# Wide attentions with unfolded weights: split products for Q, K and V, scores and P V in 64x64 quadrants, transposed O projected a step later

## What was changed

The weights are not folded. Per pair of heads j and unit there is one key product (128 channels, 512 columns) and one query product; per step one value product of two halves of 256 columns. So a step has six matmuls of 512 and six of 256 columns. Scores become 16 matmuls of 64x64 weights and 64 columns, into two PSUM banks; P V becomes 16 matmuls of 64x64 weights and 64 columns that give O transposed, which ScalarE copies; four matmuls of 128x128 weights and 128 columns project it one step later. The scores of step n+2 are issued behind P V of step n, where they stood ahead of it. ScalarE still takes six copies of 128x512 a step. GpSimd splits the transposed rows as well (two more operations of 128x512 a group), ScalarE and VectorE split the weights before the first step, layer 3's norm is computed a group earlier, and y and y2 become one buffer.

```diff
+            def key_job(un, j, bank):
+                product3(c, jobs[bank], lhs, (ch[un.u][0:DC, :], cl[un.u][0:DC, :])).then_inc(k_full, 1)
+            def query_job(un, j, bank):
+                product3(c, jobs[bank], [a[:, at:at + P] for a in (qh, ql)], (hh[i], hl[i])).then_inc(q_full, 1)
+            def value_job(un, t, bank):
                 for e in range(2):
+                    last = product3(c, jobs[bank][:, e * NJ * DH:(e + 1) * NJ * DH], lhs, [v[0:DC, at:at + NJ * DH] for v in (wvh, wvl)])
             def scores(n, un, t):
-                for b in range(2):
-                    last = T.matmul(ps_s[b * S:b * S + S, :, :], hT[:, cols], keys, start=True, stop=True)
+                for j in range(NJ):
+                    for b in range(2):
+                        for e in range(2):
+                            rows, cols = slice(e * DH, e * DH + DH), slice(t * P + b * S, t * P + b * S + S)
+                            last = T.matmul(ps_s[b * S:b * S + S, (e ^ b) * NJ + j, :], qT[un.u][rows, j, cols], kT[un.u][rows, j, cols],
+                                            start=True, stop=True)
+            def attend(t):
+                for j in range(NJ):
+                    for b in range(2):
+                        for s in range(2):
+                            last = T.matmul(ps_o[e * DH:e * DH + DH, b, j, :], vp[t % 2][rows, e, j, :], ptT[rows, j, b * S:b * S + S],
+                                            start=True, stop=True)
+            def project(n, un, t):
+                te.wait_ge(ot_out, n + 1)
+                for j in range(NJ):
+                    last = T.matmul(acc[:, t, :], oT[:, j, :, :].rearrange("p b q -> p (b q)"), wo[:, un.p * NJ + j, :],
             def step(it, u, t, last):
                 ...
                     tr = T.transpose(ps_t[:, j, :], pn[t % 2][:, 2 * j:2 * j + 2, :], c.w["ident"][:, :])
                 tr.then_inc(pt_ready, 1)
-                    scores(n + 2, *two_on(un, t))
+                project(n - 1, ...)
                 te.wait_ge(pt_out, n + 1)
-                (P V of step n into acc)
+                attend(t)
+                scores(n + 2, *two_on(un, t))
                 if turns(u, t, last):
                     turn(...)
-                value_jobs(n + 1, *one_on(un, t))
-                for h in hs: key_job(target, h)
+                value_job(*one_on(un, t), t % 2)
+                key_job(target, j, 1 - t % 2)
+                te.wait_ge(v_done, n + 2)
+                query_job(target, j, t % 2)
         # scalar engine, step n
                 A.activation(ptT..., c.ps[:, 4, :], ACT.Copy).then_inc(pt_out, 1)
-                take_key (left over), take_values x2, probs(n + 2, t), take_key x2
+                take_query (left over)
+                act.wait_ge(o_ready, n + 1)
+                A.activation(oT.rearrange("p j b q -> p b j q"), ps_o, ACT.Copy).then_inc(ot_out, 1)
+                take_values x1, take_key x1, probs(n + 2, t)
```

More of the change, by code:

```diff
@@ L118, in setup @@
     c.w["l2_wvz"] = c.w["l2_wvz"][:, :, :]
-    for n in ("l3_wqT", "l3_wkT", "l3_wvT", "l3_wo"):
-        c.w[n] = c.w[n][:, :, :]
+    for n in ("l3_wq", "l3_wk", "l3_wv"):
+        c.w[n] = c.w[n][:, :]
+    c.w["l3_wo"] = c.w["l3_wo"][:, :, :]
     res("l2_bcol", [P, 3])
@@ L377, in by_twos, with by_twos_and_last @@
         body(n - 1, True)
+def by_twos_and_last(eng, n, body):
+    body(0, False)
+    if n > 3:
+        with eng.Fori(1, n - 2) as it:
+            body(it, False)
+    body(n - 2, False)
+    body(n - 1, True)
 def wide_attention(c, d, layer):
@@ L393, in wide_attention @@
     SW = S + 1 if null else S
+    WN = passes * 2 * NJ * DH
     pre = f"a{layer}_"
     scale = DH ** -0.5
-    wqT, wkT, wvT, wo = (c.w[f"l{layer}_w{n}"] for n in ("qT", "kT", "vT", "o"))
+    wq, wk, wv, wo = (c.w[f"l{layer}_w{n}"] for n in ("q", "k", "v", "o"))
     bias_row = {0: 0, 1: 1, 3: None}[layer]
@@ L412, in wide_attention @@
     vh, vl = [r([TG, 3, S]) for _ in range(2)], [r([TG, 3, S]) for _ in range(2)]
-    ah, al, wh, wl = (r([passes, 2, NJ, D]) for _ in range(4))
+    nhq = 1 if null else 2
+    hh, hl = [r([GT]) for _ in range(nhq)], [r([GT]) for _ in range(nhq)]
+    (kh, kl), (qh, ql), (wvh, wvl) = ((r([WN]), r([WN])) for _ in range(3))
     if masked:
@@ L453, in one_on, with slots_of, banks, null_turns @@
         return (un, t + 1) if t < TG - 1 else (un.next(), 0)
-    def pairs_of(ap, b):
+    def slots_of(ap, b):
         return ap.rearrange("p (j e) -> p j e", e=2)[:, :, ::1 - 2 * b]
+    def banks(ap):
+        return ap.rearrange("p (j s) -> p s j", s=2) if len(ap.shape) == 2 else ap.rearrange("p (j s) k -> p s j k", s=2)
     def turns(u, t, last):
-        return t == 1 and u == passes - 1 and not last if passes == 2 else t == 1 and not (last and u == 1)
+        return t == 1 and not last and (u == 0 or not null)
+    def null_turns(u, t, last):
+        return null and t == 1 and u == 1 and not last
     first = Unit(0, 0, passes)
+    second = first.next()
     with nc.Block() as block:
@@ L534, in _ @@
                 norm.rstd(pool, 0, r)
-            spread(first, 0), spread(first, 1)
-            split(first.next(), c.ctx01[:, 0 if null else 1, :])
+            pool.wait_ge(low, 1)
+            split(second, c.ctx01[:, 0 if null else 1, :])
+            spread(first, 0)
+            split_rows(0, 0)
+            spread(first, 1)
+            for r in range(norm.n):
+                norm.rstd(pool, 1, r)
             if not null:
-                norm.rstd(pool, 1), norm.bias(pool, 0)
-            spread(first.next(), 0), spread(first.next(), 1)
+                split_rows(1, 1)
+            spread(second, 0), spread(second, 1)
             scale_probs(0, first, 0)
             if not null:
-                norm.bias(pool, 1)
+                norm.bias(pool, 0), norm.bias(pool, 1)
             def body(it, last):
@@ L564, in body @@
                                 add(it - 1)
-                            if not last and u == 0 and t >= 2:
-                                norm.rstd(pool, it + 1, t - 2)
+                            if u == 1 and t < 2 and not (isinstance(it, int) and it >= c.ngroup - 2):
+                                norm.rstd(pool, it + 2, t)
                         elif not last:
@@ L611, in scores @@
+                last.then_inc(v_full, 1)
             def scores(n, un, t):
                 need(te, sub_ready, n)
-                for b in range(2):
-                    cols = slice(t * P + b * S, t * P + b * S + S)
-                    keys = kp[un.u].rearrange("p (j e) q -> p j e q", e=2)[:, :, ::1 - 2 * b, cols]
-                    last = T.matmul(ps_s[b * S:b * S + S, :, :], hT[:, cols], keys, start=True, stop=True)
-                last.then_inc(s_ready, 1)
[L619 to L627, removed]
-                                            start=True, stop=True)
-                    last.then_inc(fold_ready, 1)
-                    i += 1
@@ L631, in _ @@
-            te.wait_ge(low, 1)
[L632 to L636, removed]
+                te.sem_inc(scores_begun, 1)
+                for j in range(NJ):
[4 more added lines that the diff above has]
+                                            start=True, stop=True)
@@ new lines, in project @@
+            def project(n, un, t):
+                te.wait_ge(ot_out, n + 1)
+                if t == 0 and un.p == 0:
+                    need(te, acc_out if null else added, un.g)
+                for j in range(NJ):
+                    last = T.matmul(acc[:, t, :], oT[:, j, :, :].rearrange("p b q -> p (b q)"), wo[:, un.p * NJ + j, :],
+                                    start=(un.p == 0 and j == 0 and (t == 0 or not null)),
+                                    stop=(j == NJ - 1 and not null), skip_group_check=True)
+                if t == TG - 1 and un.p == passes - 1:
+                    if null:
+                        te.wait_ge(r0t_ready, un.g + 1)
+                        for tt in range(TG):
+                            for b in range(2):
+                                half, cols = slice(b * S, b * S + S), slice(tt * P + b * S, tt * P + b * S + S)
+                                last = T.matmul(acc[half, tt, :], r0T[0:2 * HP, cols], c.w["l3_nwo"][:, b, :],
+                                                start=False, stop=True, skip_group_check=True)
+                    last.then_inc(acc_ready, 1)
@@ new lines, in _ @@
+            te.wait_ge(low, 1)
+            te.wait_ge(w_low, passes)
+            for j in range(NJ):
+                if j >= 2:
+                    te.wait_ge(k_done, j - 1)
+                key_job(first, j, j % 2)
+            turn(0)
+            te.wait_ge(low, 2)
+            for j in range(2):
+                te.wait_ge(k_done, j + 3)
+                key_job(second, j, j)
+            te.wait_ge(hq_low, 1)
+            te.wait_ge(w_low, 2 * passes)
+            for j in range(NJ):
```

(159 more changed lines are left out.)

259 lines of the change are left out of this document (136 added, 123 removed).

## The computation

```python
def wide(x, context, mask, W_q, W_k, W_v, W_o):      # x (64, 128), context (64, 96)
    q = heads(x @ W_q)                               # 8 heads of 64 (16 in layer 3)
    k, v = heads(context @ W_k), heads(context @ W_v)
    sim = q @ k.T * 64 ** -0.5                       # layer 3: one more "null" key and value
    attn = softmax(where(mask, sim, -max))           # layer 1 has no mask
    return merge(attn @ v) @ W_o                     # layers 0, 1: + b_o; layer 3: layer norm
x = x + tanh(g) * wide(layernorm(x), ...)
```

## Where the time went without the edit

| | before |
|---|---|
| median of 3 runs | 3396.12 us |
| profiled execution: time / span | 3394.74 / 3391.8 us |
| busy over the span: PE, DVE, ACT, POOL | 92%, 68%, 45%, 35% |
| layer 0 attention, first scores to last P V | 63.0 to 424.2 us, 64 steps |
| layer 1 attention, first key product to last scores | 1058.1 to 1416.6 us, 64 steps |
| layer 3 attention, first to last scores | 2511.0 to 3278.7 us, 128 steps |
| busy in 1110 to 1420 us (310 us): PE, DVE, ACT, POOL | 301.9, 171.6, 184.3, 169.7 us |
| busy in 2510 to 3280 us (770 us): PE, DVE, ACT, POOL | 734.3, 592.0, 447.9, 454.1 us |
| scores in 2510 to 3290 us: L616, 512 matmul records | 138.1 us busy |
| transposes of the probabilities there: L666, 512 records | 78.6 us busy |

### Its profile

One profiled execution on the slowest core, in us unless ns is written; L12 is line 12 of the kernel. 1 busy time (PEld: TensorE's weight loads), 2 busy tenths in 40 slices (PEclk: granted clock), 3 DMA queues, 4 the chain that ended last, 5 costly groups with the idle time before them and its releaser, 6 DMA issues. The chain is left out here.

```text
span 3391.8 us, 72774 instructions
## 1 busy us (share of the span) xinstructions
PE 3133.1 (92%) x26178; PEld 2185.3 (64%) x26178; DVE 2316.1 (68%) x6095; ACT 1513.8 (45%) x2848; POOL 1170.9 (35%) x1376
## 2 busy tenths in 40 slices
PE   4999979999998999869997999999989999999978
PEld 3666625545546666646666888888866666666654
DVE  3766656566565555567777777777767787777766
ACT  2666512111113566536663333333345555555546
POOL 3555410000003555454440000000035565556554
PEclk9999979999999999989998999999999999999999
DMA  5000046656661000011102333333300000000001
GB/s 153 8 9 9 3 127 189 184 161 180 185 169 32 10 9 7 3 48 25 25 20 72 106 103 103 103 102 101 102 30 11 7 7 9 7 9 7 9 1 50
DMA packets 109791, 211.70 MB, mean 62 GB/s; under 512 B 18608, under 2 KB 29424, under 8 KB 109136
## 3 DMA queue, kind: packets, MB, share of 16 engines
q1 hardware_dynamic: 105232, 200.36, 20.1%
q10 hardware_dynamic: 4416, 9.59, 0.9%
HBM read 198.34 MB, written 5.77 MB: 60 GB/s over the span
## 5 line engine op out<-in xcount | busy, mean ns | idle before, releaser
L345 PE MATMUL ps<-parts 96*128 96x512 f32 (+1 forms) x1568 | 669.1, 427 | 13.3 <-DVE work L1813 7.1
L347 PE MATMUL ps<-parts 96*128 96x512 f32 (+1 forms) x1568 | 618.2, 394 | 0.0
L346 PE MATMUL ps<-parts 96*128 96x512 f32 (+1 forms) x1568 | 616.8, 393 | 0.0
L730 ACT ACTIVATE work<-ps 128x512 f32<-128x512 f32 x512 | 305.8, 597 | 394.4 <-PE ps L347 367.6
L315 POOL TENSOR_TENSOR rstd<-mv,eps 128x4 f32<-128x4 f32 x112 | 23.5, 210 | 1272.2 <-DVE mv L298 1272.1
L345 PEld LDWEIGHTS ps<-parts 96*128 96x128 f32 (+1 forms) x1568 | 296.8, 189 | 109.5 <-issue 44.5
L1766 ACT ACTIVATE work<-ps 128x512 f32<-128x512 f32 x272 | 163.0, 599 | 454.6 <-PE ps L347 454.4
L693 PEld LDWEIGHTS ps<-work 64*64 64x64 f32 x8192 | 221.7, 132 | 207.8 <-issue 207.8
L347 PEld LDWEIGHTS ps<-parts 96*128 96x128 f32 (+1 forms) x1568 | 296.0, 189 | 66.9
L839 DVE TENSOR_REDUCE work<-work 128x8 f32<-128x512 f32 (+1 forms) x256 | 175.6, 686 | 232.4 <-ACT work L742 232.0
L346 PEld LDWEIGHTS ps<-parts 96*128 96x128 f32 (+1 forms) x1568 | 297.8, 190 | 44.8
(11 more groups left out here) (304 smaller groups left out, 5588.0 us busy)
## 6 DMA issues: line engine op xcount, KB each, us to landing
work<-gate_rows SPq DMA_DIRECT2D x128, 512.0 KB, 5.5
work<-expert_rows SPq DMA_DIRECT2D x512, 128.0 KB, 2.9
work<-gate_rows SPq DMA_DIRECT2D x128, 256.0 KB, 7.7
work<-in_ctxT SPq DMA_DIRECT2D x72, 192.0 KB, 2.4
out<-x SPq DMA_DIRECT2D x16, 256.0 KB, 2.3
work<-work SPq DMA_DIRECT2D x224, 16.0 KB
work<-work SPq DMA_DIRECT2D x16, 128.0 KB, 3.2
early<-in_l0f_w ACTq DMA_DIRECT2D x1, 1536.0 KB, 13.4
```

What stands on the lines that cost most here:

```text
L345: T.matmul(out, lh, rh, start=True, stop=False)
L346: T.matmul(out, lh, rl, start=False, stop=False)
L347: return T.matmul(out, ll, rh, start=False, stop=True)
L730: A.activation(vp[t % 2][:, e, :, :].rearrange("p j c -> p (j c)"), ps_v[e], ACT.Copy).then_inc(v_done[e], 1)
```

## Measured

The kernel now needs 1.6% less time.

| | before | after |
|---|---|---|
| median | 3393.28 us (4 runs) | 3339.40 us (4 runs, 3334.95 to 3342.24) |
| ratio to before, 95% interval | | 0.984 (0.982 to 0.986) |
| profiled execution: span | 3391.8 us | 3332.9 us |
| busy: PE, DVE, ACT, POOL | 92%, 68%, 45%, 35% | 91%, 69%, 46%, 38% |
| mean step, layer 0 | 5.59 us | 5.19 us |

The kernel became 1.6% faster; 2.3% slower had been forecast. A mean step is the time from the first to the last P V of an attention, over 63 steps (127 in layer 3). The steps give back 25, 35 and 25 us; the starts of the attentions take 30 us of that away, 11.4 in layer 0, 13.4 in layer 1 and 5.6 in layer 3; what lies ahead of and between the attentions gives back some 4 us; 59 us are left, the difference of the spans.

A forecast was written before the change was run, and what follows sets the result against it. TensorE's sum was taken to set the step, with the new order adding a loop. Layer 0 +13 us, layer 1 +8 us, layer 3 +64 us less 10 us for overlap gave +75 us: 3470 us, range 3375 to 3545 us.

The forecast's parts named there:

- scores and P V: In each attention step, halving P V's columns should not help; scores and P V stay near 1.0 us each.
- The strongest way to the other side: Four quadrants take 64-column matmuls at about 15 ns a record; scores and P V 0.6 us each, kernel near 3310 us; faster 0.25.
- The loop: P V, next scores, shift, exponential, copy, next P V: 5.8 us in layer 0, 5.1 in layer 1, 6.5 in layer 3.
- The split products: Twelve 512-column matmuls a step (2.8 us) become six, plus six of half the columns: 2.1 us, saving 0.7 us.
- The projection: On TensorE in each step, it adds eight records of 133 ns, 1.0 us.
- The starts: The removed folds and the new weight splits were to about cancel.
- overlap: In layer 3, 10 us taken off the added 64 us for handovers that overlap.

## Looking back

### Why the prediction was wrong

**The main cause: scores and P V were priced at twice what they take.** The prediction held that 64x64 weights with 64 columns would go no faster than the 27 to 29 ns a record that other groups showed, so that scores and P V would stay near 1.0 us each a step. They took 0.58 and 0.51 us: 32 records, 16 to 18 ns from one to the next. This is the step that failed. The 29 ns came from matmuls with 128x64 weights and 16 columns, which fill half of the array, two quadrants; two such records at a time run side by side, and the trace has them in pairs, one pair every 58 ns. A 64x64 record fills one quadrant, and four run side by side: with 64 columns the trace has them in fours, 6 or 7 ns from one to the next, one four every 58 ns. So both kinds take 58 ns within their own part of the array, halved for the first and divided by four for the second. The order shows it: with the same matmuls issued so that one quadrant is finished before the next is used, 64 records took 2.62 us where they had taken 1.09, and the kernel 3671.9 us where it had taken 3339.4. The 27 ns of P V before the change was no floor either: it is what 128 columns take, 110 ns in each of four quadrants, and halving the columns brought that to 58 ns. The page "TensorEngine Tiling (Array Packing)" of the Trainium skill, section Tiling Modes, says that different tiles can load weights and multiply in parallel; by that rule the block could have been priced by the quadrant, and the trace agrees, with 17 ns a record over four quadrants against 41 ns when each quadrant was finished before the next.

**What that is worth.** With the scores alone issued twice, steps away from the ends of the loop body were 0.52 us longer in layer 1, 0.33 in layer 0 and 0.41 in layer 3: the block is on the path in full in layer 1 and for the most part in the others. Two blocks at half the forecast price are 0.9 us a step, over 256 steps at most some 230 us, against a distance between forecast and result of 131 us. Other terms gave part of it back.

**The strongest way to the other side was the right one.** The prediction gave it a quarter: four quadrants at about 15 ns a record, 0.6 us a block, 3310 us. The kernel took 3339.4 us with 16 to 18 ns a record. Its mechanism is what the runs showed; its number owes something to luck. 0.8 us off 256 steps is 205 us, and taken from the forecast of 3470 us that gives 3265 us and not 3310. The smaller saving on the products and the later starts, which it did not allow for, brought the measured time back near the number.

**The loop was real, and its size followed the blocks.** The prediction saw that the new order chains P V, scores of n+2, shift, exponential, copy and next P V, and that this would hold layer 3 most: forecast 6.5 us a step, measured 5.85. Two of its links were 0.9 us shorter together, which by the forecast's own sum leaves 5.6 us; the other 0.25 us was not traced. With the scores put ahead of P V again and nothing else changed, layer 3 fell to 5.54 us a step and the kernel to 3299.8 us. The order as made costs 40 us, all in layer 3.

**The split products saved 0.40 us a step, not 0.7.** Six matmuls of 256 columns go at 0.12 us, as estimated. But the query product waits for ScalarE's copy of the value product, whose PSUM bank it reuses: the pause before it is 0.15 us a step, and the first matmul behind it, like the first behind the scores, takes 0.1 us longer to the next one (0.34 us for 0.23, 0.22 us for 0.12). With the value product issued twice the kernel took 3502.1 us. 33 us of the 163 us more are stalls where layer 3's loop jumps back; the rest is 0.51 us a step of the 0.71 us issued, so the columns themselves are on the path for the most part.

**The projection** was priced at 1.0 us and took 0.99.

**The starts did not cancel.** The prediction let the removed folds and the new splits of the weights stand against each other. The three attentions together take 30 us more from their start to their first P V than before (11.4, 13.4 and 5.6 us). In layer 1 the attention now begins at 1040.4 us with its first key product at 1048.75 us, 8.3 us in, where it was 3.7 us in before: the split of the key weights stands behind VectorE's norm. The four operations of that norm take 4.51 us beside GpSimd's splits of the context, where the next four, at 1060.96 us with nothing of GpSimd's beside them, take 1.12 us. The start in the changed kernel's timeline (start us, duration us, instruction):

```profile
1043.49 4.51 DVE L310 TENSOR_SCALAR work<-x,mv,rstd 128x128 f32<-128x128 f32 x4 [1.18 <-POOL rstd L320]
...
1047.92 1.28 DVE L946 TENSOR_TENSOR parts<-early,parts 96x512 fp32r<-96x512 f32 x2
...
1048.75 0.77 PE L348 MATMUL ps<-parts 96*128 96x512 f32 x1 [10.10 <-DVE parts L946]
...
1055.05 1.27 POOL L530 TENSOR_TENSOR parts<-work,zero 128x512 fp32r<-128x512 f32 x1 [7.13 <-ACT work L811]
...
1056.40 1.26 POOL L532 TENSOR_TENSOR parts<-work,parts 128x512 fp32r<-128x512 f32 x1
...
1057.72 0.50 PE L348 MATMUL ps<-parts 128*128 128x512 f32 x1 [2.03 <-POOL parts L532]
...
1067.28 0.79 PE L348 MATMUL ps<-parts 128*128 128x512 f32 x1 [3.42 <-POOL parts L532]
```

The second chain is GpSimd's: the transposed rows must be split (2 x 1.27 us) before a query product can start, twice before the first P V. The row at 1067.28 shows the matmuls at 0.79 where 0.50 us is usual: in 1060 to 1070 us, with an idle time of 3.42 us in it, the granted clock was 0.85 of full speed, a mean over stretches at either of the two levels, 1.2 and 2.4 GHz; the start before the change, whose first key product waited 1.70 us and not 10.10, shows 1.00 from 1050 to 1080 us. That this start costs the 13 us was read from the two timelines; no run moved the splits.

**The account.** Steps of 5.8, 5.7 and 6.5 us were forecast, 5.19, 5.04 and 5.85 measured: 39, 44 and 83 us less, from which the 10 us go that the prediction had already taken off for overlap. 3470 - 156 us, + 30 us for the starts, - 4 us for what lies ahead of and between the attentions, is 3340 us; 3339.4 were measured.

### What to carry to other kernels

Price a small matmul by the part of the array that it holds and by how many such parts the issue order keeps in use: a record of 64x64 weights and 64 columns took 58 ns in its quadrant, which made 17 ns a record with four quadrants in use side by side and 41 ns when each was finished before the next. A spacing read from another form is no floor; ask first how many of those run side by side. And when an order is changed, follow one buffer round the loop through every engine's fixed order: here putting the scores back ahead of P V took another 40 us off.

### What the runs showed of the hardware

- Instruction fetch can take over in a loop. With the scores issued twice the queue for instructions had 339 packets, with scores and P V both twice 402, where the changed kernel had 91 (before: 71), and TensorE stood still up to 3.3 us at a time for no semaphore; the kernel with both twice took 553 us more where its blocks account for about 250 (0.95 us more in an undisturbed step). The page "Runtime: NRT & Kernel Launch" of the Trainium skill, section Instruction fetch mechanics, gives TensorE room for 2048 instructions, refilled in blocks of 16 KiB, and says that a taken branch out of the window forces a fetch. The trace agrees in size: 6.59 MB in 402 packets are 16 KB each. It agrees on the branch: with the scores twice, the last step of a pass took 8.4 to 9.4 us where the loop jumps back and 5.4 to 5.9 us where it does not. On how long a loop may be, the measurement decides. Counted in the traces with waits and register instructions, one pass of layer 3 has 1541 TensorE instructions in the changed kernel, and no jump back shows a stall. With the value product issued twice it has 1637, and 4 of 13 jumps back stall. One pass of layer 1 with the scores twice has 1989, and all five stall. Both of these lie under 2048, and why the stalls begin there was not tried.
- VectorE's smallest operations could become the longest beside GpSimd's: in layer 3 the two 128x8 operations of the shift took 0.17 us alone, and 0.67 and 1.21 us here, where they fell on GpSimd's scaling of the probabilities (L550) and its split of the context (L540). Timeline of the changed kernel:

```profile
2837.50 1.04 POOL L550 TENSOR_TENSOR work<-work 128x512 f32<-128x512 f32 x1
...
2837.89 0.67 DVE L905 TENSOR_TENSOR work<-work 128x8 f32<-128x8 f32 x1
...
2838.50 1.27 POOL L540 TENSOR_TENSOR parts<-parts,zero 96x512 fp32r<-96x512 f32 x1
...
2838.60 1.21 DVE L907 TENSOR_TENSOR work<-work 128x8 f32<-128x8 f32 x1
...
2839.72 0.68 DVE L908 TENSOR_TENSOR work<-ps,work 128x512 f32<-128x512 f32 x1
```

  Each small one ends within 0.1 us of the end of GpSimd's operation (2838.54, 2839.77). They stand in the loop, and the P V of that step waited 1.44 us for its copy. "SBUF — State Buffer" of the Trainium skill, section SBUF: two separate sides, says that a VectorE operation with two SBUF inputs and a GpSimd operation that reads SBUF lock each other out for a whole instruction; the trace agrees, with 0.67 and 1.21 us that end with GpSimd's operations.
